# Middle batches written out with constant waits, and new places for the dense steps

### Which function is being tuned?

```python
x = L0_attn_x                                   # (16, 512, 256)
xn = layernorm(x)
# layer 0: attention with one head of 256, and an FFN with blockwise FP4
q, k, v = split(xn @ W_qkv.T)
a0 = softmax(q * 256**-0.5 @ k.T) @ v
f0 = fp4_linear(silu(fp4_linear(xn, w_gate)) * fp4_linear(xn, w_up), w_down)   # 704 wide
x = x + a0 + f0
xn = layernorm(x)
# layer 1: attention with 16 heads of 16 and rotary embedding, and a soft decision tree
a1 = softmax(rope(xn @ Wq.T) @ rope(xn @ Wk.T).T * 0.25) @ (xn @ Wv.T)
gate = sigmoid((xn @ Wqf.T) @ routers.T)        # 255 inner nodes
leaf_prob = products_along_paths(gate)          # 256 leaves, 8 levels
f1 = (leaf_prob @ leaf_values) @ Wout.T + bias
return x + a1 + f1
```

### What does the change do?

The loop over the twelve middle periods becomes a Python loop, so all periods are straight-line code and every wait compares with a constant. The tables `DENSE`, `LATER`, `OFF_STACK`, `OFF_SPLIT`, `OFF_FIN`, `OFF_STORE` and `MAX_LAST` get new entries; what the steps compute is the same. The entries of `LATER`, some of which change by one to six positions, are left out here.

```diff
@@ -52,37 +52,38 @@
 
 
 DENSE = {
-    -8: [("ln0_stats", 0)], -4: [("ln0_apply", 0)], -3: [("load", 0)],
-    0: [("qx_magic", 0), ("qx_scale", 0), ("qx_amax", 0), ("xnT", 0), ("xnT", 1)], 2: [("v0", 0)], 4: [("q0", 0)],
-    5: [("q0", 1)], 6: [("v0", 1)], 7: [("S0", 0)], 9: [("S0", 1)], 10: [("S0", 2)], 11: [("PT", 0), ("S0", 3)],
+    -8: [("ln0_stats", 0)], -3: [("ln0_apply", 0), ("load", 0)],
+    0: [("qx_scale", 0), ("qx_amax", 0), ("xnT", 0), ("qx_magic", 0), ("xnT", 1)], 2: [("v0", 0)], 4: [("q0", 0)],
+    5: [("q0", 1), ("v0", 1)], 7: [("S0", 0)], 9: [("S0", 1)], 10: [("S0", 2)], 11: [("PT", 0), ("S0", 3)],
     12: [("xqT", 0), ("xqT", 1), ("PV0", 0)],
     14: [("g", 0), ("g", 1), ("u", 0), ("PT", 1), ("u", 1), ("PV0", 1), ("h_amax", 0), ("PT", 2)],
-    15: [("g", 2), ("h_scale", 0)], 16: [("u", 2), ("PV0", 2), ("PT", 3), ("h_magic", 0)], 20: [("g", 3), ("u", 3)],
-    21: [("PV0", 3), ("h_amax", 1), ("h_scale", 1)], 22: [("hT", 0), ("h_magic", 1), ("g", 4)], 23: [("D_half", 0)],
-    25: [("D", 0), ("ln1_stats", 0), ("g", 5)], 27: [("u", 4)],
-    28: [("u", 5), ("g", 6), ("h_amax", 2), ("hT", 1), ("ln1_apply", 0), ("h_scale", 2), ("h_magic", 2)],
-    30: [("D_half", 1), ("D", 1)], 32: [("ln1_stats", 1), ("g", 7)], 33: [("u", 6), ("u", 7), ("h_amax", 3)],
-    34: [("h_scale", 3), ("hT", 2)], 36: [("D_half", 2)], 37: [("ln1_apply", 1), ("D", 2), ("h_magic", 3)],
-    39: [("ln1_stats", 2)], 42: [("hT", 3), ("D_half", 3), ("ln1_apply", 2)], 44: [("D", 3)],
-    45: [("ln1_stats", 3), ("bias", 0)], 46: [("ln1_apply", 3), ("xn1T", 0)], 47: [("xn1T", 1), ("QK", 0), ("QK", 1)],
-    49: [("gate", 0)], 53: [("gate", 1)],
-    54: [("QK", 2), ("rope_q", 0), ("part0", 0), ("leaf", 0), ("leaf", 1), ("V1", 0), ("QK", 3), ("leaf", 2), ("leaf", 3), ("leaf", 4), ("leaf", 5)],
-    55: [("leaf", 6), ("rope_k", 0)], 56: [("rope_k", 1)], 57: [("leafT", 0)],
-    58: [("part1", 0), ("leafT", 1), ("part1", 1)], 59: [("out", 0), ("part0", 1), ("out", 1)], 60: [("V1", 1)],
+    15: [("g", 2), ("h_scale", 0)], 16: [("u", 2), ("PV0", 2), ("h_magic", 0)], 18: [("PT", 3)],
+    20: [("g", 3), ("u", 3)], 21: [("PV0", 3), ("h_amax", 1), ("h_scale", 1)],
+    22: [("hT", 0), ("h_magic", 1), ("g", 4)], 23: [("D_half", 0)], 24: [("D", 0), ("ln1_stats", 0), ("g", 5)],
+    27: [("u", 4)],
+    28: [("u", 5), ("g", 6), ("h_amax", 2), ("ln1_apply", 0), ("hT", 1), ("h_scale", 2), ("h_magic", 2)],
+    30: [("D_half", 1), ("D", 1)], 32: [("ln1_stats", 1), ("g", 7), ("u", 6), ("u", 7)],
+    34: [("h_amax", 3), ("h_scale", 3), ("hT", 2)], 36: [("ln1_apply", 1), ("D_half", 2)],
+    37: [("h_magic", 3), ("D", 2)], 40: [("ln1_stats", 2)], 41: [("ln1_apply", 2)], 42: [("hT", 3)],
+    44: [("D_half", 3)], 45: [("D", 3), ("ln1_stats", 3)], 46: [("ln1_apply", 3), ("xn1T", 0)],
+    47: [("xn1T", 1), ("bias", 0), ("QK", 0), ("QK", 1)], 49: [("gate", 0)], 53: [("gate", 1)],
+    54: [("QK", 2), ("leaf", 0), ("part0", 0), ("leaf", 1), ("QK", 3), ("leaf", 2), ("leaf", 3), ("leaf", 4), ("leaf", 5)],
+    55: [("V1", 0), ("leaf", 6)], 56: [("rope_k", 0), ("rope_q", 0), ("rope_k", 1), ("leafT", 0)], 58: [("leafT", 1)],
+    59: [("out", 0), ("part0", 1), ("out", 1), ("part1", 0)], 60: [("V1", 1)], 61: [("part1", 1)],
 }
 POSITIONS = 64
 
 LATER = {
...
@@ -99,13 +100,13 @@
 
 OFF_MAX = 16
 OFF_EXP = 42
-OFF_STACK = (2, 6, 21, 40)
-OFF_SPLIT = (33, 51, 65, 84)
+OFF_STACK = (2, 7, 16, 35)
+OFF_SPLIT = (29, 53, 65, 80)
 OFF_NM = (37, 54, 69, 85)
-OFF_FIN = (59, 76, 92, 108)
-OFF_STORE = 99
-
-MAX_LAST = (3, 5, 6, 15, 19, 21, 25, 27, 29, 30, 32, 33, 36, 39, 45, 46, 47, 48, 49, 53, 55, 56, 58, 60)
+OFF_FIN = (59, 76, 92, 109)
+OFF_STORE = 93
+
+MAX_LAST = (3, 8, 13, 21, 24, 25, 31, 33, 36, 37, 41, 44, 45, 46, 47, 49, 51, 53, 56, 58, 60, 63)
 
 
 FILLINGS = {
@@ -412,7 +413,7 @@
 
             period(FIRST, 1, 0, True, True, 1)
             period(0, 0, 0, True, True, 0)
-            with eng.Fori(0, (NBATCH - 4) // 2) as j:
+            for j in range((NBATCH - 4) // 2):
                 period(2 * j + 1, 0, 1, True, True, 1)
                 period(2 * j + 2, 0, 1, True, True, 0)
             period(NBATCH - 3, 0, 1, True, True, 1)
```

More of the change, by code:

```diff
@@ L75 @@
 LATER = {
[4 rows of a table removed]
[L80 to L85, removed]
[4 rows of a table added]
+        ("h_scale", 3): 1, ("leaf", 3): 1, ("leaf", 4): 1, ("leaf", 5): 1, ("ln0_apply", 0): 4, ("ln1_apply", 1): 8,
+        ("ln1_apply", 2): 4, ("ln1_stats", 2): 2, ("out", 0): 1, ("out", 1): 3, ("q0", 0): 1, ("qx_magic", 0): 4,
+        ("qx_scale", 0): 3, ("u", 2): 2, ("xn1T", 0): 1},
+    "gpsimd": {("bias", 0): 5, ("h_magic", 0): 3, ("h_magic", 1): 1, ("h_magic", 2): 5, ("h_magic", 3): 1,
+        ("h_scale", 0): 2, ("h_scale", 1): 2, ("h_scale", 3): 3, ("ln0_stats", 0): 1, ("ln1_stats", 1): 3,
+        ("ln1_stats", 3): 3, ("qx_magic", 0): 8, ("qx_scale", 0): 5, ("rope_q", 0): 1},
 }
```

### What did one profiled run look like?

How to read it: one execution, slowest core, us unless ns; L and a number is a source line. 1 busy time by engine, 2 the same in 40 slices (tenths; PEclk the granted TensorE clock), 3 DMA queues, 4 the chain that set the end, 5 groups by cost and what they waited for, 6 DMA issues and landing times.

```text
span 2068.9 us, 35651 instructions
## 1 busy us (share of the span) xinstructions
PE 1897.6 (92%) x11174; PEld 1251.1 (60%) x11174; DVE 1416.3 (68%) x2458; ACT 1065.1 (51%) x1661; POOL 959.2 (46%) x1054
## 2 busy tenths in 40 slices
PE   4969899999999999899999989999899999999976
PEld 3857565665756656565665756566575665656532
DVE  9546666776667677766677766677676767766674
ACT  3332454645555464555546455564555546454566
POOL 4555436354344544445355453635434454544540
PEclk7989999999999999999999999999999999999999
DMA  3001001101010110101001010110101011010110
GB/s 115 1 13 43 28 32 38 40 23 47 29 47 32 35 39 28 40 31 51 33 27 42 29 41 33 38 40 23 48 27 47 32 35 40 27 42 30 39 58 26
DMA packets 60078, 76.07 MB, mean 37 GB/s; under 512 B 14065, under 2 KB 34544, under 8 KB 59888
## 3 DMA queue, kind: packets, MB, share of 16 engines
q1 hardware_dynamic: 58096, 71.55, 10.1%
q10 hardware_dynamic: 768, 1.05, 0.2%
q0 software_dynamic: 1024, 1.05, 0.2%
HBM read 13.83 MB, written 8.39 MB: 11 GB/s over the span
## 4 chain that ended last, share of the span: by engine, by line
PE 70%; DVE 10%; issue 6%; ACT 2%; POOL 1%; ACTq 0%; DVEq 0%; POOLq 0%
PE dense L364 11%; PE dense L365 9%; PE max L794 9%; PE dense L366 9%; DVE negm L1340 6%; PE pv L824 6%; PE dense L716 5%; PE exp L808 4%; PE dense L741 4%; PE dense L746 4%; PE dense L779 3%; PE dense L734 2%; PE dense L673 1%; DVE xnT L1153 1%; PE pv L846 1%
## 5 line engine op out<-in xcount | busy, mean ns | idle before, releaser
L1340 DVE TENSOR_REDUCE negm<-max 128x2 f32<-128x1024 f32 x487 | 594.7, 1221 | 304.6 <-PE max L794 303.9
L1060 ACT ACTIVATE pe_buf<-exp 128x1024 f32<-128x1024 f32 x477 | 488.9, 1025 | 456.1 <-PE exp L808 450.2
L794 PE MATMUL max<-KS,QS 48*128 48x512 f32 x974 | 239.0, 487 | 49.6 <-DVE negm L1340 31.9
L824 PE MATMUL pv<-pe_buf,V 128*17 128x512 f32 x1952 | 258.6, 602 | 1.1 <-ACT pe_buf L1060 1.1
L794 PEld LDWEIGHTS max<-KS,QS 48*128 48x128 f32 x974 | 91.6, 185 | 234.4 <-issue 113.4
L1397 POOL TENSOR_TENSOR hv<-hv,rcp 128x704 f32<-128x704 f32 x64 | 88.9, 1388 | 291.5 <-DVE rcp L1130 291.5
L808 PE MATMUL exp<-QS,KS 50*128 50x512 f32 x954 | 206.8, 428 | 10.8 <-ACT pe_buf L1060 6.5
L364 PE MATMUL dense<-Wgu,qT 128*128 128x352 f32 x512 | 181.9, 355 | 1.1 <-DVE x L1193 1.1
L1401 POOL TENSOR_TENSOR hv<-hv,hc 128x704 f32<-128x704 f32 (+1 forms) x80 | 131.8, 1648 | 84.0 <-DVE hc L1139 84.0
L1490 POOL TENSOR_TENSOR y<-y,fo 128x256 f32<-128x256 f32 x64 | 46.8, 732 | 264.7 <-DVE fo L1349 264.7
L365 PE MATMUL dense<-Wgu,qT 128*128 128x352 f32 x512 | 165.0, 322 | 0.0
(11 more groups left out here) (232 smaller groups left out, 4098.6 us busy)
## 6 DMA issues: line engine op xcount, KB each, us to landing
QS<-parts SPq DMA_DIRECT2D x768, 32.0 KB
KS<-parts SPq DMA_DIRECT2D x736, 32.0 KB
x<-in_L_attn_x SPq DMA_DIRECT2D x16, 512.0 KB, 3.9
out<-y SPq DMA_DIRECT2D x16, 512.0 KB, 3.0
QS<-nmT ACTq DMA_DIRECT2D x128, 8.0 KB
KS<-parts POOLq DMA_DIRECT2D x32, 32.0 KB, 2.3
y<-in_L_attn_W_qkv SPq DMA_DIRECT2D x1, 768.0 KB, 8.2
pq<-in_L_ffn_w_down SPq DMA_DIRECT2D x1, 704.0 KB, 9.3
```

The source lines that it names most:

```text
L794: last = nc.tensor.matmul(pair_bank[:, a, :], QS[r:r + KDATA, j, t * P:(t + 1) * P], KS[r:r + KDATA, j, :], start=True, stop=True)
L824: last = nc.tensor.matmul(into[q:q + D + 1, :], V1[:, par, m, h, :], pe_buf[:, v % NE, :], start=(m == 0), stop=(m == T - 1))
L1060: nc.scalar.activation(pe_buf[:, s:s + 2, :], pair_bank[:, :, :], ACT.Exp, scale=D ** -0.5).then_inc(exp_done, 1)
L1340: nc.vector.tensor_reduce(negm[:, g % 2, t, a:a + 2], pair_bank[:, :, :], AX.X, ALU.max, negate=True)\
```

### How long did it take before?

| | before |
|---|---|
| time, median of three runs | 2070.28 us |
| time of the profiled execution | 2070.71 us |
| its span | 2068.9 us |
| TensorE matmul busy | 1897.6 us (92%) |
| VectorE busy | 1416.3 us (68%) |
| ScalarE busy | 1065.1 us (51%) |
| GpSimd busy | 959.2 us (46%) |
| mean granted TensorE clock | 0.981 |

### What was predicted before the run?

TensorE, busy for 92% of the span, was taken to set the time, so gains come only where it waits or issues late. Sum: 2070 - 18 (loop) - 12 (new places) = 2040 us, range 2020 to 2058.

### Did it help?

Faster: a run takes 1.6% less time than it did.

The kernel takes 2037.28 us (median of four runs, 2034.08 to 2039.60) against 2069.98 us before: a ratio of 0.9836, 95% interval 0.9822 to 0.9850, 32.7 us less. The time lies in the predicted range, 2.7 us under the predicted 2040.

What follows compares the result with a forecast made beforehand.

Steps and rivals of the forecast that it cites:

- the price of the loop, 12 x 1.5 = 18 us: Twelve looped middle periods: written with constants, each gives back 1.5 us (122.66 us looped, 121.1 straight-line), 18 us in all.
- Register arithmetic in front of the waits: In the looped periods: with the jump back, it was read as costing 1.5 us per period.
- longer code need not cost by its fetching: Instruction queues: fetching more code should not matter; the larger queue already moved 1.72 MB in 0.3% of the engines' span.
- the new places, estimated at 12 us: Fourteen periods with dense work beside attention: places chosen for constant waits take away about one microsecond each, some 12 us.
- The strongest way to the other side: Dense evictions precede the maxima's reductions: TensorE waits twice more per period at 1.6 us, giving 2097 us; slower overall 0.05.

### Why was the prediction right in sum and wrong in its terms?

**The cause of the outcome.** The 32.7 us are two parts that add up to it within the noise. The new places alone, with the loop kept, made the kernel 22.8 us faster (2048.7 against 2071.5 us). Writing out the loop alone, with the old places, made it 8.0 us faster (2063.5). By their 95% intervals that is 19 to 29 us and 4 to 15. The places are the main cause: they shorten a steady written-out period, one between two like products on TensorE at full clock, from 121.8 to 120.0 us, 1.8 us in each, while TensorE's work stays the same. The kernel after's 2037.3 us comes from other runs than the rest, in which the kernel before took 1.5 us less; differences from it below are uncertain by that much.

**The step that failed first: the price of the loop, 12 x 1.5 = 18 us.** The prediction took the looped period as 122.66 us, a mean over eleven intervals between loads of x, and the last interval, 121.1 us, as the same period in straight-line code. The mean mixed two kinds. Measured on TensorE's own program, looped periods take 121.4 us without a jump in them and 123.8 to 124.4 us with the jump back, and the very period that the prediction took as straight-line at 121.1 us takes 121.98 us. The load is issued by another queue and its moment shifts by a microsecond against TensorE; one interval of it is no price. What the loop cost is the five jumps taken, about 14 us, and the written-out periods gave 5 us of that back. Alone it is worth 8.0 us instead of 18; with the new places, where looped and written-out kernel are 2048.7 and 2037.3 us, 11.4.

**Register arithmetic in front of the waits, which the prediction counted into that price, cost nothing that can be seen.** With the same register waits but four periods to a turn, two jumps taken instead of five, the kernel took 2064.7 us, 6.8 us less than before, and a looped period without a jump is 0.4 us shorter than one with constants. It is so with the new places too: 119.7 us looped, 120.0 written out. The queue of TensorE has 1122 short register instructions in the waits of the loop (32 ns each), 96 of another kind (37 ns) and 612 wait instructions (51 ns); written out it has no register instruction in the waits and 822 wait instructions. The 0.4 us lie where matmuls wait for VectorE's reductions of the maxima: 2.2 us per period written out, 1.8 looped, with the same busy time. What holds the reductions back is open; whether the additional wait instructions do wasn't tried.

**What a jump does.** At a jump taken TensorE's branch lasts 3.3 to 3.9 us, where the one not taken at the end of the loop lasts 83 ns. At one jump of the kernel before TensorE stands idle for 2.45 us, and from 1.0 us after it starts again it is granted 1.2 instead of 2.4 GHz for a stretch. The traces of the three looped kernels hold twelve taken jumps, with stand-stills of 1.9 to 2.5 us. Around ten of them the clock fell, and these cost 2.4 to 5.8 us, the more the lower the mean clock of the interval; after two, with stand-stills of 2.1 us, it stayed up, and these cost 2.0 and 2.1. The Trainium skill, in "Runtime: NRT & Kernel Launch", section "Instruction fetch mechanics", says that instructions are fetched ahead only in sequence, and that a taken branch to a place outside the pages held has to wait for the fetch. The traces agree with it: while TensorE's branch ran, the instruction queues brought one packet of 16 KB and two or three of 8 KB at each of the twelve taken jumps, and none after the branch not taken in the kernel before. At the jump looked at, TensorE, VectorE and ScalarE start the next turn 3.2 to 3.9 us after the branch begins, GpSimd after 0.2. The clock has a page too: "TensorE: Matmul & The Clock Gate" of the Trainium skill, in its part on the clock gate, has TensorE at 1.2 GHz after idling, and the 0.50 granted from 997.3 to 1000.7 us, behind the stand-still, agrees; the two jumps after which the clock stayed up show that not every stand-still of this length is followed by it.

**That longer code need not cost by its fetching** was predicted, and no cost of it shows: the larger instruction queue moved 1.47 MB instead of 1.72, and the stand-still beside a fetch that the traces show is the one at the jumps, which the written-out code hasn't got. What makes its periods 0.4 us longer is open, as said.

**The second mis-sized term: the new places, estimated at 12 us, were worth 22.8 with the loop and 26.2 without it.** The prediction took them to shorten the waits at the maxima, by about one microsecond in each of 14 periods; it is 1.8, and the maxima are less than half of it. Their weight loads wait for VectorE's reductions 4.2 us per period instead of 6.7, but most of that lies behind matmuls that still run: the matmuls themselves wait 1.3 us for the reductions instead of 2.0. About as much came from waits that the prediction did not count: matmuls waited 0.9 us per period for ScalarE's copies `hT`, now not at all, and 0.3 us are new, for its copy `oT`. The remaining half a microsecond is TensorE's busy time (115.51 instead of 116.03 us in one period), whose ends are modelled. One place of the `hT` waits can be read off directly. In `DENSE`, `D_half` 3 moved from position 42, where it stood right behind `hT` 3, to 44. TensorE, written out with the old places:

```profile
1193.07 0.87 PE L734 MATMUL dense<-ident,hv 128*128 128x128 f32 x6
1194.50 1.53 PE L741 MATMUL dense<-Wd,hT 128*128 128x256 f32 x6 [0.56 <-ACT hT L979]
1195.96 0.50 PE L794 MATMUL max<-KS,QS 48*128 48x512 f32 x2
```

and the kernel after, at the same step:

```profile
1178.09 0.88 PE L735 MATMUL dense<-ident,hv 128*128 128x128 f32 x6
1178.90 0.50 PE L809 MATMUL exp<-QS,KS 50*128 50x512 f32 x2
1179.24 0.40 PE L795 MATMUL max<-KS,QS 48*128 48x512 f32 x2
1179.56 1.56 PE L742 MATMUL dense<-Wd,hT 128*128 128x256 f32 x6
```

Before, TensorE transposed `hv` and then stood 0.56 us until ScalarE had copied the result. Now the exponentials and maxima of a position fill that time.

**The halves of the tables belong together.** With the loop written out, new `DENSE` and `LATER` alone earn 13.5 us (2050.0 against 2063.5). The new `OFF_` tables and `MAX_LAST` alone earn nothing (2067.0), but 12.7 us on top of the new dense places (2037.3). One reason shows: the new dense places bring a wait of the matmuls for ScalarE's copy `oT`, 0.9 us per period, which the other tables shorten to 0.3; that is 0.6 of the 1.1 us per period that they earn. `MAX_LAST` by itself is about 3 us of it (2040.3 us with the old one).

**The strongest way to the other side did not come**: dense evictions in front of the reductions, two more waits of 1.6 us per period, would have given 2097 us. The weight loads of the maxima have five waits for the reductions per period after the change and seven in written-out code with the old places.

**So the sum was right by two errors that cancel**: 18 predicted and 8.0 to 11.4 measured for the loop, 12 predicted and 22.8 to 26.2 measured for the places.

### What carries over to other kernels?

Read the price of a loop from intervals on the bottleneck engine's own program, one by one, and not from a mean or from another queue: long and short intervals that alternate say that the jump costs, and that fewer jumps buy most of what writing out buys. A schedule's tables are tested in halves and as a whole; a half that earns nothing alone can earn as much as the other once that stands. What a new order is worth is read from the waits of the matmuls: here the weight loads' waits for the reductions fell by 2.5 us per period, those of the matmuls by 0.7, and the period became 1.8 us shorter. A sum that comes out right is no proof of its terms.

### What did the runs show of the hardware that I had not expected?

A taken jump holds TensorE's queue for 3.3 to 3.9 us here. On the other queues the branch instruction itself lasts 40 to 63 ns, but VectorE and ScalarE too go on only 3.2 us later, and packets of code arrive on the instruction queues meanwhile. Around ten of twelve jumps TensorE's granted clock fell as well: a jump cost between 2.0 us (mean clock of the interval 1.00) and 5.8 us (0.96). And a period with constant waits was 0.4 us longer than one with waits on registers (121.8 against 121.4 us); the cause of that is open.
